# An eight-stage transformer kernel: the last steps of a stage take turns with the first steps of the next, and one mask matmul gets narrower

**Trace summary.** The page is one execution under the profiler, slowest core; times in us unless marked ns, Lnnn a source line. Parts: engine busy times, 40 slices in busy tenths (PEclk is TensorE's granted clock), DMA queues, the critical chain, the costliest instruction groups (busy, mean ns, idle before and its releaser), DMA issues.

```text
span 2564.6 us, 40394 instructions
## 1 busy us (share of the span) xinstructions
PE 2217.0 (86%) x15616; PEld 1274.5 (50%) x15616; DVE 1536.8 (60%) x3054; ACT 1152.8 (45%) x1855; POOL 740.2 (29%) x1049
## 2 busy tenths in 40 slices
PE   4887588888755988897997899899899999999888
PEld 1333355555533544554664344344565666656555
DVE  5674676666746777773554666210677676766674
ACT  1565355555630444564332355422454554545433
POOL 2443433332103666442000221000323223232123
PEclk6898799999887999998998899999899999999999
DMA  5210010000005433212000220000355453544342
GB/s 177 92 58 4 19 24 20 18 22 18 18 13 157 153 119 99 72 40 92 1 1 29 92 74 23 29 1 0 131 164 170 130 165 119 179 136 145 112 87 63
DMA packets 173469, 196.68 MB, mean 77 GB/s; under 512 B 47338, under 2 KB 144030, under 8 KB 168414
## 3 DMA queue, kind: packets, MB, share of 16 engines
q1 hardware_dynamic: 173278, 194.11, 24.9%
HBM read 93.46 MB, written 92.08 MB: 72 GB/s over the span
## 4 chain that ended last, share of the span: by engine, by line
PE 43%; DVE 4%; issue 2%; DMA 2%; ACT 1%; POOL 1%; SPq 0%; POOLq 0%; DVEq 0%; ACTq 0%
PE PS L2292 5%; PE PS L2314 4%; PE PS L2072 4%; PE PS L2299 4%; PE PS L1926 2%; PE PS L2271 2%; PE PS L1914 2%; PE PS L1916 2%; PE PS L556 2%; PE PS L2277 1%; PE PS L2331 1%; PE PS L539 1%; PE PS L520 1%; PE PS L2326 1%; PE PS L543 1%
## 5 line engine op out<-in xcount | busy, mean ns | idle before, releaser
L2447 ACT ACTIVATE AR<-PS,AR 128x512 f32<-128x512 f32 x256 | 173.4, 684 | 112.0 <-DVE AR L2380 111.8
L694 ACT ACTIVATE AR<-PS 128x1024 f32<-128x1024 f32 x160 | 163.2, 1024 | 131.9 <-PE PS L543 69.6
L1269 ACT ACTIVATE AR<-PS 128x1024 f32<-128x1024 f32 x160 | 162.3, 1024 | 126.3 <-PE PS L1008 125.3
L1117 DVE TENSOR_REDUCE AR<-PS 128x2 f32<-128x768 f32 (+1 forms) x192 | 159.8, 864 | 61.6 <-PE PS L990 38.7
L2380 DVE TENSOR_REDUCE AR<-PS 128x2 f32<-128x1024 f32 x128 | 156.7, 1224 | 11.4 <-DVE PS L2377 0.9
L2498 POOL TENSOR_TENSOR RA<-AR,RA 128x288 f32<-128x288 f32 x128 | 89.2, 697 | 238.3 <-ACT AR L2447 238.2
L2292 PE MATMUL PS<-AR 64*128 64x200 f32 (+2 forms) x1280 | 148.8, 360 | 2.8 <-ACT AR L2447 2.8
L1816 POOL TENSOR_TENSOR AR<-AR 128x1024 f32<-128x1024 f32 x32 | 75.4, 2356 | 233.6 <-DVE AR L1652 233.6
L2299 PE MATMUL PS<-CC,AR 128*128 128x128 f32 x1024 | 138.8, 279 | 0.9 <-DVE RA L2386 0.9
L2299 PEld LDWEIGHTS PS<-CC,AR 128*128 128x128 f32 x1024 | 113.3, 141 | 42.2 <-issue 37.5
L2292 PEld LDWEIGHTS PS<-AR 64*128 64x128 f32 x1280 | 104.3, 188 | 52.7 <-issue 43.3
(11 more groups left out here) (358 smaller groups left out, 5120.2 us busy)
## 6 DMA issues: line engine op xcount, KB each, us to landing
ZD<-RC SPq DMA_DIRECT2D x32, 1152.0 KB, 4.2
AR<-ZD SPq DMA_DIRECT2D x32, 640.0 KB
ZP<-AR SPq DMA_DIRECT2D x128, 160.0 KB, 2.6
SP<-AR SPq DMA_DIRECT2D x40, 384.0 KB, 2.6
AR<-SP SPq DMA_DIRECT2D x128, 96.0 KB
RA<-SP SPq DMA_DIRECT2D x32, 384.0 KB
SP<-AR SPq DMA_DIRECT2D x40, 256.0 KB, 2.9
RC<-RC SPq DMA_DIRECT2D x64, 130.0 KB
```

Of the source, the lines that this page charges most:

```text
L694: e.activation(self.PT[m % 6], C.PS[:, 2 * s:2 * s + 2, :], ACT.Exp).then_inc(S["s_turned"].sem, 1)
L1117: i = e.tensor_reduce(nm[:, :, 4 * up + q:4 * up + q + 1], src[:, :, a:a + wd], AX, ALU.max, negate=True)
L1269: e.activation(self.PT[m % 6], C.PS[:, 2 * s:2 * s + 2, :], ACT.Exp).then_inc(S["s_turned"].sem, 1)
L2447: i = e.activation(self.PP[n % 5][:, hh, 16:528], C.bank[2 * (n % 2) + hh], ACT.Exp, bias=self.NMX[n % 4][:, hh:hh + 1], accum_out=self.DE ...
```

**Old kernel.**

| | before |
|---|---|
| time, median of 3 runs | 2575.3 us (2575.22 to 2575.44) |
| the profiled execution: its own time, its span | 2566.34 us, 2564.6 us |
| TensorE busy (matmuls) | 2217.0 us, 86% of the span |
| VectorE busy | 1536.8 us, 60% |
| ScalarE busy | 1152.8 us, 45% |
| GpSimd busy | 740.2 us, 29% |
| granted TensorE clock, mean over the span | 0.930 |

**Computes.**

```python
x = layernorm(x + L0_attn(x))   # 16 heads of 8, causal                        stage 1, Paired(0)
x = layernorm(x + L0_ffn(x))    # 2 layers, 8 heads of 64, windows of 64       stage 2, Local
x = layernorm(x + L1_attn(x))   # 16 heads of 8, relative positions            stage 3, Shifted
x = layernorm(x + L1_ffn(x))    # 8 experts, top 2                             stage 4, Experts
x = layernorm(x + L2_attn(x))   # 16 heads of 8, causal, ALiBi                 stage 5, Paired(2)
x = layernorm(x + L2_ffn(x))    # ternary weights, 512 hidden, 3 nonlinear     stage 6, Ternary
x = layernorm(x + L3_attn(x))   # 16 heads of 64, clipped relative positions   stage 7, Clipped
x = layernorm(x + L3_ffn(x))    # 16 experts in 4 groups, top 4, 2 shared      stage 8, Routed

# L1_attn, the part that the narrower mask belongs to
r = sinusoid_rel_pos(S, dk)
term1 = einsum('bhqd,bhkd->bhqk', Q, K)
term2 = einsum('bhqd,kd->bhqk', Q, r)
term3 = einsum('hd,bhkd->bhk', u, K)[:, :, None, :]
term4 = einsum('hd,kd->hk', v, r)[None, :, None, :]
scores = (term1 + term3 + rel_shift(term2 + term4)) / sqrt(dk)
attn = softmax(scores, axis=-1)
```

**Modification.** Each stage names a head (first steps of its plan) and a tail (last steps). `sequence` makes one list of all steps: "enter" of a stage, then its head and the tail of the stage before in turns, then "open", then the rest. At "enter" an engine waits for what the stage before has done ahead of its tail, at "open" for all of it. Tails: Paired after `take` 15, Local the last 17 steps, Shifted after `take` 15, Experts after `turnx` 2, Ternary from `outward` 2 on, Clipped and Routed none. Heads: Local up to `v` 0 (five tiles' q and k), Shifted 15 steps (first split rows and their fetches), Experts up to `gate1` 1, Paired(2) up to the first scores, Ternary 8 steps, Clipped up to the first scores, Paired(0) and Routed none. Buffers in AR, RA, RC and banks are placed so that a head and the tail beside it use different ones; Local's first step `proj` is renamed `lin`. Paired sets up VP on GpSimd in place of VectorE. In Shifted the mask matmul of three of each four upper blocks has 130 columns in place of 256.

```diff
+def sequence(made):
+    out = []
+    for n, s in enumerate(made):
+        head, tail = list(s.plan[:s.head]), list(made[n - 1].plan[len(made[n - 1].plan) - made[n - 1].tail:]) if n else []
+        out.append(("enter", n, None))
+        both = len(head) + len(tail)
+        a = b = 0
+        while a + b < both:
+            if b * len(tail) <= a * len(head) and b < len(head) or a == len(tail):
+                out.append(("step", n, head[b]))
+                b += 1
+            else:
+                out.append(("step", n - 1, tail[a]))
+                a += 1
+        out.append(("open", n, None))
+        out += [("step", n, x) for x in s.plan[s.head:len(s.plan) - s.tail]]
+    s = made[-1]
+    return out + [("step", len(made) - 1, x) for x in s.plan[len(s.plan) - s.tail:]]

 @block.tensor
 def _(e):
     w = Waits(e)
-    for n, s in enumerate(made):
-        opening(w, n)
-        if n:
-            loaded(w, stages[n - 1])
-        s.tensor(e, w)
+    for what, n, step in line:
+        if what == "enter":
+            enter(w, n)
+            loaded(w, n)
+        elif what == "open":
+            opening(w, n)
+        elif step[0] in made[n].parts["t"]:
+            made[n].on_tensor(e, w, step)
...
+    def over(w, n, steps):
+        done = C.last(steps, made[n].parts, made[n].S)
+        for engine in "tvsg":
+            if engine in done:
+                w.wait_ge(done[engine][0], *done[engine][1])
+
+    def enter(w, n):
+        if n and made[n - 1].tail:
+            s = made[n - 1]
+            if s.past is None:
+                over(w, n - 1, s.plan[:len(s.plan) - s.tail])
+            else:
+                for name, *key in s.past:
+                    w.wait_ge(s.S[name], *key)
+        elif n:
+            over(w, n - 1, made[n - 1].plan)
...
 class Paired:
-            for x in range(2):
-                i = e.memset(self.VP[x], 0.0)
...
 # (the same two pairs of memsets, now in on_gpsimd's "init")
 class Shifted:
                     if up:
-                        m = 128 if q == 3 else 256
+                        m = 128 if q == 3 else 130
                         i = e.matmul(o[:, a:a + m], W["idb"], self.upcor[:, 0:m], start=False, stop=True)
-        self.early = Turns(first, 6, ahead)
+        self.early = Turns(first, 2, ahead)
 class Local:
         for n in range(5):
             shift(n)
-            plan.extend([("proj", n, 0), ("proj", n, 1), ("square", n, 0), ("square", n, 1)])
+            plan.extend([("lin", n, 0), ("lin", n, 1), ("square", n, 0), ("square", n, 1)])
             summed(n)
-            if n < 2:
-                plan.extend([("v", n), ("even", n)])
+            if n == 3:
+                plan.extend([("v", 0), ("even", 0), ("v", 1), ("even", 1)])
 class Experts:
-                if n % 16 == 3 and n // 16 + 1 < NB:
+                if n % 16 == 7 and n // 16 + 1 < NB:
                     todo = gate(n // 16 + 1)
 class Ternary:
-            turn_tensor(e, C, b, C.bank[7]).then_inc(S["t_turnx"].sem, 1)
+            turn_tensor(e, C, b, C.bank[6]).then_inc(S["t_turnx"].sem, 1)
```

More of the change, by code:

```diff
@@ L357 @@
 class Begin:
+    head, tail, past, sent = 0, 0, None, ("pad",)
     def __init__(self, C):
@@ L595, in on_vector @@
         b7 = C.bank[7]
-        if kind == "init":
-            vi = S["v_init"]
-            for x in range(2):
-                i = e.memset(self.VP[x], 0.0)
[L600 to L605, removed]
+        if kind == "lin":
             b, x = key
@@ L723, in on_gpsimd @@
                 i = e.memset(KS, 1.0)
+            i.then_inc(S["g_init"].sem, 1)
+            for x in range(2):
+                i = e.memset(self.VP[x], 0.0)
+            i.then_inc(S["g_init"].sem, 1)
+            w.wait_ge(S["g_init"], part=2)
+            for x in range(2):
+                i = e.memset(self.VP[x][:, :, 8:9], 1.0)
             i.then_inc(S["g_init"].sem, 1)
@@ new lines, in on_sync @@
+        kind, key = step[0], step[1:]
+        if kind == "init" and self.kind == 2:
+            w.wait_ge(S["g_init"], part=1)
+            for _, KS in self.CK:
+                for r in range(2):
+                    e.dma_start(KS[64 * r + 48:64 * r + 57], C.A["ar"].unsqueeze(1).broadcast_to((9, 2, 512))).then_inc(S["y_ar"].sem, 16)
+        elif kind in ("sa", "sb"):
+            b, x = key
+            p, st = self.PARTS[self.pt.slot[step]], S["y_store", x]
+            z = self.SP[b % 2][x].rearrange("(a p i) -> p a i", a=6, p=128)
+            for k in range(4 * (b - 2), 4 * (b - 2) + 4):
+                w.wait_ge(S["y_fetch", k % 5], k)
+            w.wait_ge(S["v_sa" if kind == "sa" else "g_sb"], *key)
+            if x:
+                e.dma_start(z[:, 0:3, :], p[:, 0:3, :]).then_inc(st.sem, 16)
+                e.dma_start(z[:, 3:5, :], p[:, 0:2, :]).then_inc(st.sem, 16)
+                e.dma_start(z[:, 5:6, :], p[:, 0:1, :]).then_inc(st.sem, 16)
+            else:
+                for n, a, c in ((0, 0, 3), (1, 3, 2), (2, 5, 1)):
+                    e.dma_start(z[:, a:a + c, :], p[:, n:n + 1, :].broadcast_to((128, c, 512))).then_inc(st.sem, 16)
+        elif kind == "fetch":
+            k, = key
+            b, c = k // 4, k % 4
+            f = S["y_fetch", k % 5]
+            w.wait_ge(S["g_init"], part=1)
+            w.wait_ge(S["y_ar"])
+            w.wait_ge(S["t_turned"], 5 * (k - 5) + 4)
+            for x in (1, 0):
+                z = self.SP[b % 2][x].rearrange("(r i) -> r i", r=48)
+                w.wait_ge(S["y_store", x], b)
+                for r in range(2):
+                    e.dma_start(self.CK[k % 5][1 - x][64 * r:64 * r + 48].rearrange("p h i -> p (h i)"),
+                                z[:, 1024 * (2 * c + r):1024 * (2 * c + r) + 1024]).then_inc(f.sem, 16)
+            if self.kind == 2:
+                for r in range(2):
+                    e.dma_start(self.CK[k % 5][0][64 * r + 48:64 * r + 57].rearrange("p h i -> p (h i)"),
+                                C.A["al"][:, 1024 * (2 * c + r):1024 * (2 * c + r) + 1024]).then_inc(f.sem, 16)
+        elif kind == "rows":
+            k, = key
+            QS, z, mb = self.CK[k % 5][0], self.ZM[k % 2], self.MB[k % 2]
+            w.wait_ge(S["y_rows", k % 2], k - 2)
+            w.wait_ge(S["g_rows"], k)
+            e.dma_start(z.rearrange("(a p i) -> p a i", a=3, p=16), mb).then_inc(S["y_out"].sem, 16)
+            w.wait_ge(S["y_out"], k)
+            for r in range(2):
+                e.dma_start(QS[64 * r + self.M0:64 * r + self.M0 + 3].rearrange("p h i -> p (h i)"),
+                            z.rearrange("(a r i) -> r a i", a=3, r=2)[r]).then_inc(S["y_rows", k % 2].sem, 16)
@@ L858, in __init__ @@
         self.plan = self.order()
+        self.tail = len(self.plan) - 1 - self.plan.index(("take", 15))
         self.parts = {
@@ L957, in on_tensor @@
             w.wait_ge(*self.seven.freed(*step))
+        if step in self.early.before:
+            w.wait_ge(*self.early.freed(*step))
         if kind == "lk":
@@ new lines, in on_sync @@
+        kind, key = step[0], step[1:]
+        if kind == "sb" or kind == "sa" and key[3]:
+            b, gi, x = key[0:3]
+            p, st = self.buffers(b, gi, x)[1], S["y_store", gi, x]
+            z = self.SP[b % 2][gi][x].rearrange("(a p i) -> p a i", a=6, p=128)
+            for c in range(2):
+                k = 4 * (b - 2) + 2 * gi + c
+                w.wait_ge(S["y_fetch", k % 4], k)
+            w.wait_ge(*self.done(b, gi, x))
+            if x:
+                e.dma_start(z[:, 0:3, :], p[:, 0:3, :]).then_inc(st.sem, 16)
+                e.dma_start(z[:, 3:5, :], p[:, 0:2, :]).then_inc(st.sem, 16)
+                e.dma_start(z[:, 5:6, :], p[:, 0:1, :]).then_inc(st.sem, 16)
+            else:
+                for n, a, c in ((0, 0, 3), (1, 3, 2), (2, 5, 1)):
+                    e.dma_start(z[:, a:a + c, :], p[:, n:n + 1, :].broadcast_to((128, c, 512))).then_inc(st.sem, 16)
+        elif kind == "fetch":
+            k, = key
+            b, gi, c0 = k // 4, k // 2 % 2, k % 2
+            QS, KS = self.CK[k % 4]
+            w.wait_ge(S["t_turned"], 10 * (k - 4) + 9)
+            for x in range(3):
+                src = self.SP[b % 2][gi][x].rearrange("(r i) -> r i", r=96)[:, 2048 * c0:2048 * c0 + 2048]
+                dst = QS[0:96, x - 1, :, :] if x else KS[0:96]
+                w.wait_ge(S["y_store", gi, x], b)
+                e.dma_start(dst.rearrange("p h i -> p (h i)"), src).then_inc(S["y_fetch", k % 4].sem, 16)
+        elif kind == "flip":
+            k, = key
+            QS, z, mb = self.CK[k % 4][0], self.ZM[k % 2], self.MB[k % 2]
+            w.wait_ge(S["y_rows", k % 2], k - 2)
+            w.wait_ge(S["s_flip"], k)
+            e.dma_start(z.rearrange("(p i) -> p i", p=48), mb).then_inc(S["y_out"].sem, 16)
+            w.wait_ge(S["y_out"], k)
+            for x in range(2):
```

(211 more changed lines are left out.)

730 lines of the change are left out of this document (234 added, 496 removed).

**Estimate beforehand.** TensorE was taken to bound most of the kernel, but not the joints between its stages. Idle time returned, 84 us, less 6 for barriers, plus 5 for masks, gave 83 us: 2492 us, between 2462 and 2526.

**After the run.** New time over old: 0.9743, so faster.

The changed kernel takes 2506.9 us (median of four runs, 2504.72 to 2510.68) against 2575.3 us; the ratio is 0.9743, 95% interval 0.9721 to 0.9764. The forecast was 2492 us with a range of 2462 to 2526.

The account below looks back on a forecast made before the run.

Parts of the forecast that it names:

- The sum: Whole kernel: 84 us of returned idle time, less 6 us for barriers, plus 5 us for masks, 83 us faster.
- Idle time at the joints: Around six joints between stages, TensorE was read as idle 139 us together in 380 us, at a lowered clock.
- About 60% of it comes back: At six joints, moving the next stage's fill into the drain before returns about 60% of TensorE's idle time, 84 us.
- the first two joints: Joints from stage 1 to 2 and 2 to 3: roughly 20 and 30 us of idle time expected back.
- the whole wait: Second joint: TensorE's 18.5 us wait for the split rows' transfer should pass under the drain.
- The other four joints: Third to sixth joint: 7, 17, 6 and 4 us of idle time expected back.
- 5 us of the narrower mask: Stage 3: masks of 130 columns save 9.8 us of TensorE's time; 5 counted because VectorE often limits that stage.
- 6 us for the barriers ahead of the drains: Six joints: the barrier now set ahead of each drain costs some 1 us each, 6 us.
- The strongest way to a slower time: Six joints: waiting head steps lengthen drains beyond the fills' shrinkage, about 5 us each, near 2600 us; slower: chance 0.03.

**Why the forecast was right in its direction and too large in its sum.**

The main cause of the measured gain is that at six joints the first steps of a stage take turns with the last steps of the stage before. With the turns taken out and all the rest of the change kept, the kernel took 2568.5 us, a ratio of 0.9992 (0.9973 to 1.0012) to before, while the whole change took 2506.9 us, a ratio of 0.9743.

In what follows the drain span of a stage is the time from its first batch to its last batch done, and the fill is the time from there to the first matmul of the next stage behind its head.

- **The sum.** The forecast took 84 us of returned idle time, less 6 us for barriers, plus 5 us for the mask: 83 us. Measured were 68 us by the medians, 66 by the ratio, and 61 between the two profiled executions.
- **Idle time at the joints bounds what can be had: nothing contradicts it.** The forecast read 139 us of TensorE idle in 380 us around six joints. In stretches of the same length after the change 87 us are left, and 60.4 us were gained at the joints.
- **About 60% of it comes back, 84 us net of the lengthened chains: this is the term that was mis-sized.** It measured 60.4 us, 43% of the 139, by the places in the two traces, and that holds the barriers too, so it stands against 84 - 6 = 78. The fills shrank by 107.6 us, but the drains in front of them grew by 47.2 us. The forecast said that head steps share VectorE's queue with the drain and gave that no price beyond the 60%.
- **The miss lies in the first two joints: 20 and 30 us forecast, 5.8 and 14.6 us measured.** With the first joint alone closed again the kernel took 2513.1 us, so that joint is worth 6 to 9 us; with the second alone closed, 2516.9 us, 10 to 15 us. At the first joint the drain grew from 88.4 to 102.0 us: head steps stand between its steps on TensorE and VectorE. The largest single piece, 4.7 us, is a projection matmul behind a matmul of stage 2 that waits for that stage's memsets and its shifted copy. At the second joint the whole fill was only 25.8 us before the change, less than the 30 us forecast; the idle time that the forecast took a share of lies partly inside the drain and inside stage 3. The last of the split rows was stored at 752 us, near the end of the drain, so that TensorE still waited 5.4 us of the former 18.5 us for them; the forecast had the whole wait pass under the drain.
- **The other four joints** were forecast at 34 us together and measured 40.0. That agreement is one of net sums: at the third joint the 11.5 us are a fill shorter by 23.7 us and a drain longer by 12.2 us, and the forecast had neither. It made up for 6 of the 29.6 us missed at the first two, which was luck.
- **The drain is not a pure loss.** With the whole tail in front of the whole head at five of the six joints the drains nearly had their old length and the kernel took 2552.7 us: the fill at the first joint was 37.2 us where the turns make it 16.6.
- **5 us of the narrower mask: somewhat too much.** TensorE's mask matmuls fell from 54.3 to 44.4 us in all. With masks of 256 columns again the kernel took 2508.4 us, 2 to 4 us more, which is inside the noise.
- **6 us for the barriers ahead of the drains:** no row stood behind it. The run with the whole tail first keeps these barriers, and its five drains are 5.0 us longer than before the change, so the size is possible and the rest of the 47.2 us is not theirs.
- **What the forecast left out:** with stage 1's memsets on GpSimd, its first score matmul starts at 27.1 us, not 29.6. With no turns, and this kept, the median was nevertheless within 2 us of before.
- **The strongest way to a slower time** (head steps ahead of the normalise chains lengthen each drain by more than the fill shrinks) exists as a mechanism. It lengthened every drain, by 1.9 to 13.6 us, but no fill shrank by less than that.

Steps waited behind others in the order of their queue. The Trainium skill, "TensorE: Matmul & The Clock Gate", section "Architectural detail: the array is 16× 32×32, not 1× 128×128", states that ScalarE and VectorE work strictly first in, first out, while TensorE can pull weight loads ahead of matmuls in flight. This case's trace agrees with it: with a `lin` matmul that waits for ScalarE between two projection pieces, the pieces start 6.1 us apart, and 1.4 us apart without it.

**What to carry to other kernels.**

When two stages overlap in in-order queues, count twice: what the next stage's start gains, and what each of its steps that waits costs the drain behind it; here the second took 44% of the first. An idle time read over a wide stretch is not yet a fill: measure the fill by its own marks before taking a share of it. Doing the head's setup (memsets, shifted copies) before the drain begins should help, but was not tried here. Look at what stands first behind the last barrier. One reordering of one tile there, a 1.9 us scale put ahead of another tile's sum, took the kernel from 2506.9 to 2491.8 us (15 us by the medians, 11 by the ratios and the traces), more than the 6 to 9 us that the overlap of that whole joint had brought.

**What was not expected of the hardware.**

A shorter fill can show in TensorE's granted clock too. In the stretches around the third and the sixth joint it went from 0.71 and 0.89 to 0.93 and 1.00, and over the whole span from 0.930 to 0.94. Around the first two joints, where the fills shrank by 19.4 and 20.4 us, it only went from 0.70 and 0.73 to 0.72 and 0.75. The same fp32 matmuls of 512 columns in stage 7, before and after (duration min/median/max):

```profile
L2271 PE MATMUL PS<-XT,RA x128: 590/593/1193, 1806.2 to 2384.9; 128*128 128x512 f32 x128
L2228 PE MATMUL PS<-XT,RA x128: 590/592/697, 1741.6 to 2323.1; 128*128 128x512 f32 x128
```

592 and 1,193 ns fit the two clock levels of 2.4 and 1.2 GHz. Before, the four matmuls from 1806.2 to 1808.9 us, right behind the last copy to XT of stage 6, took 1061 to 1193 ns each; after, none of the group takes over 697 ns. So part of the 61 us may be faster matmuls and not shorter waits; how much wasn't separated.
